# Two-layer graph attention: the softmax kept in natural rows, and its transposed blocks moved by DMA

## What was changed

The exponential becomes one instruction over 128 partitions, in place and in natural rows; the sums are then whole, and the copies across halves go. VectorE transposes into t_p (two instructions), and SyncE moves the blocks to p_t with eight DMAs of 32 partitions x 2 KB per pair; the product with the values waits for them. The transpose stands before the subtraction of the maximum. TensorE's slot order becomes: values, key/query tile, input transposes, a further tile, product, scores, tile, projection. The residual is loaded two pairs ahead. Residual add and statistics stay where they were.

```diff
 # SyncE
+            def shuffle():
+                for b in range(2):
+                    for nh in range(HALVES):
+                        for mh in range(HALVES):
+                            r_n, r_m = Q * (HALVES * b + nh), Q * (HALVES * b + mh)
+                            sp.dma_start(p_t[r_m:r_m + Q, nh, :, :], t_p[r_n:r_n + Q, mh, :, :]
+                                         ).then_inc(shuffled, LOADED)
...
                 if s.has(1):
-                    sp.wait_ge(out_ready, s.count(0) + Z_CREDIT)
+                    sp.wait_ge(t_ready, s.count(2))
                     sp.sem_inc(passed, 1)
...
+                    sp.wait_ge(pv_done, s.count(1))
+                    sp.sem_inc(passed, 1)
+                    shuffle()
 # TensorE
             def slot(s):
-                next_tiles(s, QKA[s.p])
-
                 if s.k == 0:
                     pe.wait_ge(wv_low, 2 * s.layer + 2)
                 if not v_ahead(s, 0):
                     values(s, 0)
+                next_tiles(s, QKA[s.p])
+                next_x(s)
                 next_tiles(s, QKM[s.p])
...
-                late = bool(QKM[s.p])
-                if not late:
-                    next_scores(s)
                 pe.wait_ge(v_kept, s.count(1) + V_CREDIT)
-                pe.wait_ge(pt_ready, s.count(1))
+                pe.wait_ge(shuffled, s.count(1, MOVES))
...
                 last.then_inc(pv_done, 1)
-                if late:
-                    next_scores(s)
+                next_scores(s)
                 next_tiles(s, QKB[s.p])
 # ScalarE
+            def exp(b):
+                nc.scalar.activation(e_s[b][:], e_s[b][:], ACT.Exp, scale=SCALE).then_inc(exp_done, 1)
...
-                keep_tiles(s, QKA[s.p])
-                keep_tiles(s, QKM[s.p])
...
+                if QKM[s.p]:
+                    keep_tiles(s, QKA[s.p] + QKM[s.p])
...
                 nc.scalar.copy(by_graph(y_h), y_of(ps_y)).then_inc(yh_kept, 1)
...
-                keep_tiles(s, QKB[s.p])
+                if not QKM[s.p]:
+                    keep_tiles(s, QKA[s.p] + QKB[s.p])
 # VectorE
             def transpose_p(b):
-                nc.vector.transpose(p_t[:], e_s[b][:].rearrange("p (h c) -> p h c", h=H)).then_inc(pt_ready, 1)
+                for mh in range(HALVES):
+                    last = nc.vector.transpose(t_p[:, mh, :, :], rows_of(e_s[b])[:, :, mh * Q:(mh + 1) * Q])
+                last.then_inc(t_ready, 1)
...
                 if s.has(2):
                     dve.wait_ge(s_done, s.count(3))
-                    add_mask()
-                    subtract_max(s.count(3), steps + 3)
+                    add_mask(b)
+                    find_max(b, s.count(3))
+                if s.has(1):
+                    dve.wait_ge(normed, s.count(2))
+                    dve.wait_ge(shuffled, s.count(1, MOVES))
+                    transpose_p(1 - b)
+                if s.has(2):
+                    subtract_max(b, s.count(2, SOFTMAX_STEPS) + 1)
                 if s.has(1) and v_ahead(s, 1):
                     keep_v(s, 1)
-                if s.has(1):
-                    dve.wait_ge(normed, s.count(2))
-                    dve.wait_ge(pv_done, s.count(1))
-                    transpose_p(1 - b)
```

More of the change, by code:

```diff
@@ L115, in gnn_kernel @@
         v_s = [sb(f"v_s{b}", [P, E]) for b in range(2)]
-        t_s = sb("t_s", [P, H * NODES])
+        t_p = sb("t_p", [P, HALVES, H, Q])
         e_s = [sb(f"e_s{b}", [P, H * NODES]) for b in range(2)]
-        p_t = sb("p_t", [P, H, NODES])
+        p_t = sb("p_t", [P, HALVES, H, Q])
         y_h = sb("y_h", [P, E], FP32R)
@@ L122, in gnn_kernel @@
         z_out = [sb(f"z_out{b}", [P, E]) for b in range(2)]
-        red = sb("red", [P, H * HALVES])
-        red_x = sb("red_x", [P, H * HALVES])
         row_max = sb("row_max", [P, H])
-        row_sum = sb("row_sum", [P, H * HALVES])
-        row_inv = sb("row_inv", [P, H * HALVES])
+        row_sum = sb("row_sum", [P, H])
+        row_inv = sb("row_inv", [P, H])
         stats = sb("stats", [P, 6])
@@ L171, in gnn_kernel @@
         normed = sem("normed")
-        pt_ready = sem("pt_ready")
+        t_ready = sem("t_ready")
+        shuffled = sem("shuffled")
         yh_kept = sem("yh_kept")
@@ L183, in gnn_kernel @@
         V_CREDIT = YL_CREDIT = Z_CREDIT = 1
-        SOFTMAX_STEPS = 4
+        SOFTMAX_STEPS = 2
+        MOVES = 2 * HALVES * HALVES * LOADED
         POOL_STEPS = 3
@@ L312, in _ @@
                 sp.dma_start(b_p[:, layer, :], weights[layer][3].unsqueeze(0).to_broadcast([P, E])).then_inc(bias_in, LOADED)
-            sp.dma_start(x_res[0][:], sources[0][0:P, :]).then_inc(res_loaded[0], LOADED)
+            for m in range(2):
+                sp.dma_start(x_res[m][:], sources[0][m * P:(m + 1) * P, :]).then_inc(res_loaded[m], LOADED)
             sp.dma_start(idn[:], ident).then_inc(ident_in, LOADED)
@@ L323, in _ @@
                 load_x(0, m * P, m % 4)
+            def shuffle():
[5 more added lines that the diff above has]
+                                         ).then_inc(shuffled, LOADED)
+            sp.wait_ge(t_ready, 1)
+            shuffle()
             def slot(s):
@@ L365, in slot @@
                              ).then_inc(stored[s.k % 2], LOADED)
+                if s.has(2):
+                    layer, row = s.pair(2)
+                    if layer > 0:
+                        sp.wait_ge(stored[s.k % 2], s.ring(2 - PAIRS, 2, 1))
+                        sp.sem_inc(passed, 1)
+                    sp.dma_start(x_res[s.k % 2][:], sources[layer][bass.ds(row, P), :]
+                                 ).then_inc(res_loaded[s.k % 2], LOADED)
             def load_last(layer):
@@ L463, in values, with next_x @@
                       lambda r: wv_h[:, r, :], lambda r: wv_l[:, r, :]).then_inc(v_done, 1)
-            def slot(s):
-                next_tiles(s, QKA[s.p])
[L468 to L472, removed]
+            def next_x(s):
                 if s.has(AHEAD) and s.pair(AHEAD)[0] > 0:
@@ L479, in slot @@
                     transpose_x(s.k % 4)
-                late = bool(QKM[s.p])
-                if not late:
-                    next_scores(s)
+            def slot(s):
+                if s.k == 0:
+                    pe.wait_ge(wv_low, 2 * s.layer + 2)
+                if not v_ahead(s, 0):
+                    values(s, 0)
+                next_tiles(s, QKA[s.p])
+                next_x(s)
+                next_tiles(s, QKM[s.p])
                 pe.wait_ge(v_kept, s.count(1) + V_CREDIT)
-                pe.wait_ge(pt_ready, s.count(1))
+                pe.wait_ge(shuffled, s.count(1, MOVES))
                 pe.wait_ge(yl_kept, s.count(0) + YL_CREDIT)
@@ L495, in slot @@
                                                     v_s[s.k % 2][rows, DH * h:DH * h + DH],
-                                                    p_t[rows, place(g, hh), :],
+                                                    p_t[rows, :, place(g, hh), :],
                                                     start=True, stop=True)
                 last.then_inc(pv_done, 1)
-                if late:
-                    next_scores(s)
+                next_scores(s)
                 next_tiles(s, QKB[s.p])
@@ L617, in slot @@
                     split_w(s.layer + 1, V1)
+                if QKM[s.p]:
+                    keep_tiles(s, QKA[s.p] + QKM[s.p])
+                    if switch and s.k == GROUP - 2:
+                        act.wait_ge(qk_done, TILES * PAIRS // GROUP * (s.layer + 1))
+                        split_w(s.layer + 1, K0)
+                        split_w(s.layer + 1, K1)
                 act.wait_ge(pv_done, s.count(1))
@@ L623, in slot @@
                     split_w(s.layer + 1, Q1)
-                keep_tiles(s, QKB[s.p])
+                if not QKM[s.p]:
+                    keep_tiles(s, QKA[s.p] + QKB[s.p])
                 if s.has(2):
                     act.wait_ge(shifted, s.count(3))
-                    exp(s.k % 2, (0,))
-                    exp(s.k % 2, (1,))
+                    exp(s.k % 2)
             run_slots(act, slot, between=split_w_proj)
@@ L634, in _ @@
         def _(dve):
[L635 to L644, removed]
@@ L646, in add_mask, with rows_of @@
-            def add_mask():
-                nc.vector.tensor_tensor(t_s[:].rearrange("p (h c) -> p h c", h=H),
-                                        ps_s[:].rearrange("p (h c) -> p h c", h=H),
+            def rows_of(e):
+                return e[:].rearrange("p (h c) -> p h c", h=H)
+            def add_mask(b):
+                nc.vector.tensor_tensor(rows_of(e_s[b]), ps_s[:].rearrange("p (h c) -> p h c", h=H),
                                         mask[:].unsqueeze(1).to_broadcast([P, H, NODES]),
@@ L650, in add_mask, with find_max @@
                                         ALU.add).then_inc(masked, 1)
-            def subtract_max(count, steps):
-                t = t_s[:].rearrange("p (h c) -> p h c", h=H)
+            def find_max(b, count):
```

(36 more changed lines are left out.)

## The computation

```python
qkv = (x @ Wqkv + bqkv).reshape(b, n, 3, h, dh)
q, k, v = ...
mask = adj + jnp.eye(n, dtype=adj.dtype) > 0
scores = jnp.einsum('bhnd,bhmd->bhnm', q, k) * scale
scores = jnp.where(mask[None, None], scores, jnp.finfo(scores.dtype).min)
attn = jax.nn.softmax(scores, axis=-1)
y = jnp.einsum('bhnm,bhmd->bhnd', attn, v)
...
x = _layernorm(x + y @ Wproj + bproj)      # layer 0, then the same for layer 1
```

## The kernel as it stood

| | before |
|---|---|
| time, median of 3 runs | 1944.53 us (1944.43 to 1947.05) |
| profiled execution: time, span | 1947.16 us, 1945.4 us |
| busy share PE, DVE, ACT, POOL | 92%, 71%, 55%, 34% |
| granted TensorE clock, mean | 0.965 of full |
| exponential (L544) | 1024 pieces, 629 ns each, 644.0 us in all |
| key bias copy 128x512 (L524), for scale | 775 ns each |
| mask add, 128x1024 (L647) | 1210 ns each |
| scores, 64 matmuls; values product, 64 matmuls (one slot) | 1.15 us; 0.86 us |
| store of 256 KB (hidden<-z_out) | 2.1 us from issue to landing |
| PE waits in 1400 to 1800 us (layer 1) | 14.7 us in 7 for xt_l, 3.0 us in 7 for y_l |

### Its profile

The page is one execution under the profiler, slowest core; times in us unless marked ns, Lnnn a source line. Parts: engine busy times, 40 slices in busy tenths (PEclk is TensorE's granted clock), DMA queues, the critical chain, the costliest instruction groups (busy, mean ns, idle before and its releaser), DMA issues.

```text
span 1945.4 us, 55526 instructions
## 1 busy us (share of the span) xinstructions
PE 1786.8 (92%) x22784; PEld 1418.1 (73%) x22784; DVE 1382.8 (71%) x2196; ACT 1072.0 (55%) x1681; POOL 663.3 (34%) x784
## 2 busy tenths in 40 slices
PE   6889989999899998999898999999999999999996
PEld 5677777777777777777676777777777777777774
DVE  3677776777767677777776767777767777767676
ACT  4555555555456555555655555555565655655643
POOL 2233333333333333332544333333333333333334
PEclk9899999999999999999999999999999999999998
DMA  5011111111111111122221111111111111121111
GB/s 181 26 58 51 50 60 57 50 51 56 60 51 50 52 65 50 50 66 83 72 72 61 50 53 64 51 60 56 51 57 61 50 66 51 50 67 51 45 40 44
DMA packets 67072, 113.80 MB, mean 58 GB/s; under 512 B 8864, under 2 KB 17184, under 8 KB 66848
## 3 DMA queue, kind: packets, MB, share of 16 engines
q1 hardware_dynamic: 66848, 110.27, 17.3%
HBM read 76.69 MB, written 33.55 MB: 57 GB/s over the span
## 4 chain that ended last, share of the span: by engine, by line
PE 59%; DVE 19%; ACT 14%; issue 6%; DMA 1%; SPq 1%; POOL 0%; POOLq 0%; ACTq 0%; DVEq 0%
PE ps_qk L380 11%; ACT e_s L544 11%; PE ps_qk L381 10%; PE ps_qk L382 10%; PE ps_zt L380 4%; PE ps_zt L382 4%; PE ps_zt L381 4%; PE ps_v L382 4%; PE ps_v L381 4%; PE ps_v L380 4%; DVE row_max L656 3%; DVE t_s L658 3%; DVE t_s L647 3%; DVE xt_l L672 3%; ACT xt_h L532 3%
## 5 line engine op out<-in xcount | busy, mean ns | idle before, releaser
L544 ACT ACTIVATE e_s<-t_s 32x512 f32<-32x512 f32 x1024 | 644.0, 629 | 351.1 <-DVE t_s L658 340.7
L380 PE MATMUL ps_qk<-xt_h,wqk_l 128*128 128x512 f32 x1024 | 430.9, 421 | 78.1 <-DVE xt_l L672 70.6
L381 PE MATMUL ps_qk<-xt_l,wqk_h 128*128 128x512 f32 x1024 | 418.6, 409 | 0.0
L382 PE MATMUL ps_qk<-xt_h,wqk_h 128*128 128x512 f32 x1024 | 418.1, 408 | 0.0
L774 POOL TENSOR_TENSOR e_s<-e_s,row_inv 128x1024 f32<-128x1024 f32 x128 | 245.3, 1916 | 402.7 <-DVE row_inv L665 402.7
L524 ACT ACTIVATE k_x<-ps_qk,b_kx,half 128x512 f32<-128x512 f32 x256 | 185.2, 775 | 256.6 <-PE ps_qk L382 254.4
L380 PEld LDWEIGHTS ps_qk<-xt_h,wqk_l 128*128 128x128 f32 x1024 | 201.5, 197 | 132.2 <-issue 68.3
L813 POOL TENSOR_SCALAR var_eps<-mean_var 128x1 f32<-128x1 f32 x128 | 29.6, 231 | 783.7 <-DVE mean_var L766 783.7
L730 DVE TENSOR_TENSOR v_s<-ps_v,b_v 128x512 f32<-128x512 f32 x128 | 87.5, 684 | 272.3 <-PE ps_v L382 272.3
L380 PE MATMUL ps_zt<-wp_h,y_l 128*128 128x512 f32 x512 | 218.5, 427 | 61.3 <-DVE y_l L747 52.2
L382 PEld LDWEIGHTS ps_qk<-xt_h,wqk_h 128*128 128x128 f32 x1024 | 201.6, 197 | 50.2
(11 more groups left out here) (48 smaller groups left out, 2459.8 us busy)
## 6 DMA issues: line engine op xcount, KB each, us to landing
x_in<-x_t SPq DMA_DIRECT2D x64, 256.0 KB, 3.3
x_res<-x SPq DMA_DIRECT2D x64, 256.0 KB, 2.9
hidden<-z_out SPq DMA_DIRECT2D x64, 256.0 KB, 2.1
x_in<-hidden SPq DMA_DIRECT2D x64, 256.0 KB, 2.8
x_res<-hidden SPq DMA_DIRECT2D x64, 256.0 KB, 2.9
out<-z_out SPq DMA_DIRECT2D x64, 256.0 KB, 2.1
w_stage<-wqkv SPq DMA_DIRECT2D x12, 512.0 KB, 5.8
w_stage<-wproj SPq DMA_DIRECT2D x4, 512.0 KB, 5.0
```

The source lines that it names most:

```text
L380: nc.tensor.matmul(ps, lhs_l(t), rhs_h(t), start=(t == 0), stop=False)
L381: nc.tensor.matmul(ps, lhs_h(t), rhs_l(t), start=False, stop=False)
L382: last = nc.tensor.matmul(ps, lhs_h(t), rhs_h(t), start=False, stop=(t == KT - 1))
L544: last = nc.scalar.activation(e[r_m:r_m + Q, :, nh, :], t[r_n:r_n + Q, :, mh, :], ACT.Exp, scale=SCALE)
```

## Measured

Run time went up by 3.1%.

The changed kernel takes 2006.13 us (median of 4 runs, 2002.98 to 2008.75) against 1944.48 us before: a ratio of 1.0314, 95% interval 1.0299 to 1.0329. It is 62 us slower.

A forecast was written before the change was run, and what follows sets the result against it. TensorE bounds the kernel, busy 92% of the span. Layer 0 stays about level; layer 1 adds 18 us of waits plus a third of up to 48 us of half pace: 1974 us forecast, range 1900 to 2025.

The forecast's parts named there:

- this wait, its slot and its chain: Slot 3's product waits for eight DMAs, landing 11 us after slot 2's product: about 3.3 us in layer 0, 2.8 in layer 1.
- the wait for xt_l: TensorE in layer 0, slot 3: about 2.2 us a group, which should go as the exponential drops from 5.0 to perhaps 1.2 us.
- the other three slots: Slots other than slot 3 have 12 to 15 us of work in that place and wait for nothing.
- its own terms: Layer 1's waits go from 2.5 to 3.6 us a group, 18 us over 16 groups, plus a third of up to 48 us.
- the clock in layer 1: The longer wait may halve TensorE's pace in layer 1: some 3 us a group, up to 48 us, a third counted.
- the term for the issues: Before slot 3's product, eight DMA issues at 0.48 us take 3.8 us; the last lands some 2 us after its issue.
- when TensorE comes: TensorE wants slot 3's product 7.6 us after the end of slot 2's product, 8.2 us in layer 1.
- a gain that could not be kept: TensorE's wait for y_l in slot 2 stays near 0.8 us; layer 0 waited about 2.0 us for y_l, mostly there.

## Review

### Why the prediction had the direction and missed the size

**The main cause.** The block moves were put between the transpose and the product that needs them, as eight DMAs that one engine issues one after another. In slot 3, which between its product and the one before has only scores, a projection, a value tile (2.8 us) and in layer 1 the input transposes, TensorE waits for them: 136.6 us in 32 waits. With the transfers left out and all else kept, the kernel took 1823.5 us instead of 2006.1; so they cost 183 us, the slow clock behind the waits included, and the rest of the change gains 123 us on the 1946.9 that the kernel before took beside that run. The loss is the difference of the two (62 us against the 1944.5 us of the first runs).

**What held.** The prediction named this wait, its slot and its chain, and that the wait for xt_l (70.6 us before) would go with the one-piece exponential: it is 9.8 us after. An exponential takes 1.06 us instead of 5.0. It had the other three slots free of waits in the middle of the run, and they are. It forecast 30 us slower, 1974 us (its own terms add to 32); it came out 62 us slower. Nearly all of that is layer 1: a group there was to lose 2.1 us, 1.1 in waits and 1.0 in clock, and lost 4.2. Of these, 1.9 us is waits that the profile names (2.3 to 4.2), 0.5 us standstills that it does not explain (0.4 to 0.8), and the rest, about 1.8 us, fits the clock (an estimate: 5.0 us a group more at 0.50, and in layer 0 filling the wait took away 4.5 us at 0.50 and gave back 1.6 us).

**The step that failed first: the clock in layer 1.** The prediction allowed for the half pace behind the longer wait, up to 48 us there, 3 us a group, and counted a third of it, 1.0 us. It came in every group, with about 1.8 us: the granted clock in 1070 to 1800 us fell from 0.99 to 0.95, and the time at 0.50 rose from 1.3 to 6.3 us a group. TensorE waits for 3.9 us and then runs at 0.50 (in layer 1 too the first key/query matmul takes 0.79 us instead of 0.40). With 12 matmuls of no use in the wait, and the transfers as late as ever, the clock stayed at 0.99 and the kernel took 1973.5 us. So 33 us of the 2006.1 came back with the clock, while the last transfer still landed 11.5 us after slot 2's product. In layer 0 the loss was there before too (0.96), and the prediction rightly counted it on both sides.

**The second, of about the same size: the term for the issues, and when TensorE comes.** The prediction took 0.48 us an issue from the loads at the start (four in 1.91 us) and eight issues for 3.8 us. These transfers took 0.62 us each, 4.96 for eight, and the landing 2.06 us as estimated. The forecast for slot 3's wait was 3.3 us in layer 0 and 2.8 in layer 1; it is 4.4 and 3.9. The issues put the last landing off by 1.0 us, but the transposes ended 5.0 us after slot 2's product and not 5.6, so that the landing came at 11.5 us instead of 11. The other half of the miss is TensorE, which was ready at 7.2 us (7.8 in layer 1) instead of 7.6 (8.2), the third step below. Issued half by SyncE and half by ScalarE, the same transfers made TensorE wait 1.6 to 2.3 us a group, and the kernel took 1884.2 us, faster than before. With a quarter of the bytes and eight issues from one engine it took 1995.9 us, in one run. It is the number of issues in a row, not what they move. The Trainium skill, "Trainium Kernel Development and Optimization", Key Constraints, says that issuing from several engines saves only the sequencer's issue time; the trace agrees (4.96 us for eight from one engine, 2.46 and 2.63 us side by side from two), and here this was the time that counted.

**The third, smaller: a gain that could not be kept.** The prediction left 0.8 us of wait for y_l in slot 2; it is 0.2 us after. But TensorE then only comes earlier to the product that waits for the transfers, whose chain starts at the product before: about 0.4 us a group went straight into that wait. An earlier arrival at a wait that is set elsewhere is worth nothing.

**The fourth: the last slots, for which the prediction had no term.** They lose some 13 us. TensorE stands there before the product for 15.4 us in 4 waits for which the profile names no releaser, up to 4.3 us each. The trace shows whose they are: in each of the four the last of the eight transfers landed 0.1 us before the product began. With the transfers left out, the last two groups and what follows took 102.4 us, with them 119.0, and 106.5 in the kernel before.

**What stays open.** The standstills in layer 1 that have no releaser, and that grew with the 12 extra matmuls, weren't pursued. The order alone and the exponential alone weren't run, so the gain of 123 us is not split between them. Nor was it run whether a key/query tile ahead of slot 3's product would hide the transfers.

### What to carry to other kernels

When work moves from an engine to DMAs on the path between a producer and its consumer, count the issues in a row plus one landing, and hold that against the least work that the consumer's engine has in between, slot by slot: three slots of four had room, and the fourth set the time. Take the price of an issue from transfers of the same kind, and share the issues among engines that are free before giving up the idea: here that turned a loss of 62 us into a gain of 63. And price a wait of TensorE with the slow stretch behind it: here a wait that was 2 us longer cost about as much again in clock.

### What the runs showed of the hardware

- An issue of a transfer of 32 rows within SBUF took 0.62 us on SyncE, with 16 KB as with 64 KB, and 0.62 to 0.66 us when ScalarE and SyncE issued side by side; the landing came 1.8 us (16 KB) and 2.0 us (64 KB) after the issue. The loads of 128 rows at the start took 0.48 us an issue, and single loads and stores of 128 rows in the middle of the run (622 to 639 us) 0.33 to 0.37 us. The Trainium skill, "DMA: Bandwidth & Descriptors", Rules for kernel authors, says that a transfer under 64 KB pays mostly overhead; the trace agrees, as 16 KB took only 0.2 us less to land than 64 KB.
- In layer 1 a wait of 3.9 us was followed by a granted clock of 0.50 (the 1.2 GHz level) in all of 13 groups; before, where the wait was about 2 us, the clock fell in five of 13, and its mean stayed at 0.99. Matmuls without use in the wait of 3.9 us kept it at 0.99 too.
- Eight exponentials on 32 partitions took 5.0 us, one on 128 partitions with the same elements 1.06 us.
